# A vision tokenizer with attention and routed experts: the per-patch pixel sums read from a second, small load of the pixels

## The edit

The feats sums no longer read the image's own buffer. A new buffer `feats_pixels` has two slots of 128x1024 (512 KB each); each of the eight sums of an image has a load of its own into slot k % 2, and load k waits until sum k-2 (counted over images) is done. The sums run one image earlier than before: those of image t+2 in the tail of image t. The tail is put in another order on each engine: `turn_feats`, layer norm, `turn_qn` and `make_q` come ahead of the second pooling half, the stacking between the pooling steps, and the router behind the projection. The last image but one has a call of its own outside the loop (`after=False`: no further image to sum). Loads of the image's quarters no longer wait for the sums.

```diff
+            XF = sb(one, "feats_pixels", 2, PIX // QUARTERS)
...
+            FEATS = QUARTERS * CH
...
                 def load_quarter(t, q):
                     wait(sp, s_made, at(t, QUARTERS, q + 1 - QUARTERS))
-                    wait(sp, feats_summed, at(t, QUARTERS, q + 1 - QUARTERS))
...
+                def load_feats(t, ahead, steps):
+                    for k in steps:
+                        wait(sp, feats_summed, at(t, FEATS, ahead * FEATS + k - 1))
+                        sp.dma_start(XF[:, k % 2, :], x_img[ahead:][t, :, k % CH, k // CH * QP:(k // CH + 1) * QP]).then_inc(feats_loaded[k % 2], 16)
...
+                def load_image(t):
+                    for q in range(QUARTERS):
+                        load_quarter(t, q)
+                    if not isinstance(t, int) or t + 1 < NB: load_feats(t, 1, range(2, FEATS))
+                    if not isinstance(t, int) or t + 2 < NB: load_feats(t, 2, range(0, 2))
...
                 def turn_feats(t):
-                    wait(pe, feats_summed, at(t, QUARTERS, QUARTERS))
-                    wait(pe, s_taken, at(t, QUARTERS, 0))
+                    wait(pe, feats_summed, at(t, FEATS, FEATS))
+                    wait(pe, s_taken, at(t, QUARTERS, -1))
...
                 def turn_qn(t):
                     wait(pe, qn_ready, at(t, 1, 1))
+                    wait(pe, s_taken, at(t, QUARTERS, 0))
...
                     if T: score_pair(t, PAIRS - 1)
+                    if T and more: turn_feats(t + 1)
                     if B:
                         attn_out(a, 0)
                         attn_out(a, 1)
                     if T:
                         pool_pixels(t, range(0, 2))
                         turn_scores(t, 1, r)
-                        pool_pixels(t, range(2, 4))
+                        pool_pixels(t, range(2, 3))
+                        if more: turn_qn(t + 1)
+                        pool_pixels(t, range(3, 4))
                         turn_probs(t, 1)
+                        if more: make_q(t + 1)
                     if B: attn_final(a)
                     if T:
-                        if more: turn_feats(t + 1)
                         pool_pixels(t, range(4, 6))
-                        if more: turn_qn(t + 1)
-                        pool_pixels(t, range(6, 7))
-                        if more: make_q(t + 1)
-                        pool_pixels(t, range(7, 8))
+                        if more: stack_q(t + 1, range(0, 2))
+                        pool_pixels(t, range(6, 8))
                     if B: turn_h1(a)
                     if T:
                         aggregate(t, 0)
                         aggregate(t, 1)
-                    if B: router(a)
-                    if T:
-                        if more: stack_q(t + 1, range(0, 2))
+                        if more: stack_q(t + 1, range(2, 4))
                         project(t)
-                    if B: logits(a)
-                    if T and more: stack_q(t + 1, range(2, 4))
+                    if B:
+                        router(a)
+                        logits(a)
...
                     if T:
+                        if more: take_r(t + 1)
                         take_zs(t, range(0, 2))
                         exp_scores(t, 1)
-                        take_zs(t, range(2, 4))
-                        if more: take_r(t + 1)
+                        take_zs(t, range(2, 3))
+                        if more: take_qn(t + 1)
+                        take_zs(t, range(3, 4))
+                        if more: take_q(t + 1)
                         take_zs(t, range(4, 6))
-                        if more: take_qn(t + 1)
-                        take_zs(t, range(6, 7))
-                        if more: take_q(t + 1)
-                        take_zs(t, range(7, 8))
+                        if more: take_qs(t + 1, 0)
+                        take_zs(t, range(6, 8))
                     if B: take_h1(a)
-                    if T: take_agg(t)
-                    if B: take_router(a)
-                    if T and more:
-                        take_qs(t + 1, 0)
-                        take_qs(t + 1, 2)
-                    if B: exp_route(a, 0)
+                    if T:
+                        take_agg(t)
+                        if more: take_qs(t + 1, 2)
+                    if B:
+                        take_router(a)
+                        exp_route(a, 0)
...
+                def sum_feats(t, steps):
+                    for k in steps:
+                        wait(dve, feats_loaded[k % 2], at(t - 1, 16 * QUARTERS, 16 * (k // CH + 1)))
+                        wait(dve, r_turned, at(t, 1, 0))
+                        dve.tensor_reduce(R[:, k % CH, k // CH * LPQ:(k // CH + 1) * LPQ], XF[:, k % 2, :].rearrange(
+                            "p (l n) -> p l n", n=N2), AX.X, ALU.add).then_inc(feats_summed, 1)
...
                     if T:
                         take_scores(t, QUARTERS - 1)
-                        if more: sum_feats(t + 1, 0, 0)
+                        if more: stats_r(t + 1)
                         scale_scores(t, 1)
                     if B:
                         gate_out(a, 0)
                         gate_out(a, 1)
                     if T:
-                        if more:
-                            sum_feats(t + 1, 0, 1)
-                            sum_feats(t + 1, 1, 0)
+                        if more: norm_q(t + 1)
                         softmax_shift(t, 1)
-                        if more: sum_feats(t + 1, 1, 1)
+                        if after: sum_feats(t + 2, range(0, 1))
                         softmax_divide(t, 1)
-                        if more:
-                            sum_feats(t + 1, 2, 0)
-                            sum_feats(t + 1, 2, 1)
+                        if after: sum_feats(t + 2, range(1, 2))
                         take_probs(t, 1)
-                        if more:
-                            sum_feats(t + 1, 3, 0)
-                            sum_feats(t + 1, 3, 1)
-                    if B: add_attn(a)
-                    if T and more:
-                        stats_r(t + 1)
-                        norm_q(t + 1)
+                        if after: sum_feats(t + 2, range(2, 4))
+                        if more: q_low(t + 1)
                     if B:
+                        add_attn(a)
                         stats_attn(a)
-                        norm_u(a)
                     if T:
-                        if more:
-                            q_low(t + 1)
-                            take_qs(t + 1, 1)
+                        if after: sum_feats(t + 2, range(4, 5))
+                        if more: take_qs(t + 1, 1)
+                    if B: norm_u(a)
+                    if T:
+                        if after: sum_feats(t + 2, range(5, FEATS))
+                        if more: take_qs(t + 1, 3)
                         take_h0(t)
                         stats(H0, LH, amv, tstep, h0_var)
-                        if more: take_qs(t + 1, 3)
                         tstep.finish()
                     if B:
                         astep.finish()
                         softmax_logits(a)
...
                         pixel_rstd(t, 3)
+                        if more: feats_rstd(t + 1)
                         spread(t, 2)
                         spread(t, 3)
```

More of the change, by code:

```diff
@@ L125, in build @@
         setup_done = sem("setup_done")
-        feats_summed = sem("feats_summed")
+        feats_summed, feats_loaded = sem("feats_summed"), [sem(f"feats_pixels_loaded{i}") for i in range(2)]
         r_turned, r_taken, r_var, r_rstd = sem("r_turned"), sem("r_taken"), sem("r_var"), sem("r_rstd")
@@ L329, in move_splits @@
                             load_raw(i + RAW_SLOTS)
+                load_feats(0, 1, range(0, 2))
                 move_splits(range(0, SPLITS[0]))
+                load_feats(0, 1, range(2, 4))
                 load_quarter(1, 0)
+                load_feats(0, 1, range(4, 6))
                 move_splits(range(SPLITS[0], SPLITS[1]))
+                load_feats(0, 1, range(6, 8))
                 load_quarter(1, 1)
                 move_splits(range(SPLITS[1], SPLITS[2]))
+                load_feats(0, 2, range(0, 2))
                 load_quarter(1, 2)
                 load_quarter(1, 3)
+                load_feats(0, 2, range(2, FEATS))
+                load_feats(0, 3, range(0, 2))
                 move_splits(range(SPLITS[2], 3 * E6))
@@ L344, in _ @@
                 fill(1, 1)
-                for q in range(QUARTERS):
-                    load_quarter(2, q)
+                def load_image(t):
[3 more added lines that the diff above has]
+                    if not isinstance(t, int) or t + 2 < NB: load_feats(t, 2, range(0, 2))
+                load_image(2)
                 fill(2, 0)
-                for q in range(QUARTERS):
-                    load_quarter(3, q)
+                load_image(3)
                 fill(3, 1)
-                with sp.Fori(2, NB // 2) as j:
```

(37 more changed lines are left out.)

## The computation

```python
# x: (32 images, 256 channels, 64, 64); patches of 4x4 pixels: hw = 256 patches, n = 16 pixels each
reduce_feats = x.mean((3, 5)).reshape(b, c, hw).transpose(0, 2, 1)          # the "feats"
unf = ...                                                                   # (b, hw, n, c)
q = _ln(reduce_feats, ln_q_w, ln_q_b) @ Wq.T                                # the query chain
kv = _ln(unf, ln_kv_w, ln_kv_b) @ Wkv.T
attn = softmax(einsum('bhpd,bhpnd->bhpn', q * scale, k))                    # over the 16 pixels
aggre = einsum('bhpn,bhpnd->bhpd', attn, v)                                 # the pooling
h = reduce_feats + aggre @ proj_w.T + proj_b
h = _layernorm(h + attention(h))          # 8 heads over 256 tokens of an image, with a gate
h = _layernorm(h + experts(h))            # router, best 2 of 6 experts, three layers each
```

## Where the time went without the edit

| | |
|---|---|
| time, median of 3 (lowest, highest) | 3272.55 us (3268.5, 3273.16) |
| the profiled execution: time, span | 3268.4 us, 3265.8 us |
| TensorE (PE) busy, whole span | 2800.3 us, 86% |
| VectorE (DVE) busy | 2187.8 us, 67% |
| ScalarE (ACT) busy | 1442.2 us, 44% |
| GpSimd (POOL) busy | 1300.2 us, 40% |
| eight feats sums per image, x256 | 301.9 us, 1210 ns each |
| mean granted TensorE clock | 0.897 |

### Its profile

The page is one execution under the profiler, slowest core; times in us unless marked ns, Lnnn a source line. Parts: engine busy times, 40 slices in busy tenths (PEclk is TensorE's granted clock), DMA queues, the critical chain, the costliest instruction groups (busy, mean ns, idle before and its releaser), DMA issues. The chain is left out here.

```text
span 3265.8 us, 60333 instructions
## 1 busy us (share of the span) xinstructions
PE 2800.3 (86%) x19420; PEld 2505.0 (77%) x19420; DVE 2187.8 (67%) x5313; ACT 1442.2 (44%) x3197; POOL 1300.2 (40%) x1954
## 2 busy tenths in 40 slices
PE   3899998899989988988898899889899897799980
PEld 2888888888888888888887888778888785677770
DVE  4466776676666666677667766776677663677775
ACT  1244444444444444444444444444444442456553
POOL 2433333333333333333333333333333332355665
PEclk8688998899889988999889988998899887899995
DMA  5522222222222222222222222222122110677768
GB/s 181 181 93 79 78 78 78 78 78 78 78 78 78 78 78 78 78 78 78 78 78 78 78 78 78 78 78 78 66 89 78 64 61 11 239 268 263 268 216 320
DMA packets 122693, 354.63 MB, mean 109 GB/s; under 512 B 20256, under 2 KB 59680, under 8 KB 118304
## 3 DMA queue, kind: packets, MB, share of 16 engines
q1 hardware_dynamic: 94032, 308.07, 27.3%
q0 software_dynamic: 13248, 36.72, 2.9%
q10 hardware_dynamic: 15344, 9.00, 0.9%
HBM read 298.66 MB, written 110.76 MB: 125 GB/s over the span
## 5 line engine op out<-in xcount | busy, mean ns | idle before, releaser
L517 PEld LDWEIGHTS bank<-attn_spread,x_turned 128*128 128x128 f32 x4096 | 579.3, 228 | 16.0 <-POOL attn_spread L1320 7.0
L517 PE MATMUL bank<-attn_spread,x_turned 128*128 128x64 f32 x4096 | 580.9, 310 | 0.0
L708 ACT ACTIVATE score_weights_or_pooled<-bank 128x512 f32<-128x512 f32 x448 | 344.4, 824 | 469.9 <-PE bank L517 458.2
L487 PE MATMUL bank<-score_weights_or_pooled,x_image 128*128 128x64 f32 x4096 | 515.2, 271 | 0.0
L1011 DVE BATCH_NORM_STATS2 bn_pixels<-x_turned 128x6 f32<-128x256 f32 x1024 | 380.2, 415 | 187.0 <-ACT x_turned L708 176.0
L487 PEld LDWEIGHTS bank<-score_weights_or_pooled,x_image 128*128 128x128 f32 x4096 | 500.5, 194 | 0.0
L708 ACT ACTIVATE x_turned<-bank 128x512 f32<-128x512 f32 x512 | 306.1, 598 | 349.1 <-PE bank L476 344.8
L1320 POOL TENSOR_TENSOR attn_spread<-attn_scaled,pixel_token_mask 128x512 f32<-128x512 f32 x128 | 164.8, 1308 | 386.5 <-DVE attn_scaled L1049 386.5
L476 PE MATMUL bank<-ident,x_image 128*128 128x128 f32 x2048 | 312.4, 276 | 1.3 <-DVE score_weights_or_pooled L1005 1.3
L908 DVE TENSOR_REDUCE feats<-x_image 128x64 f32<-128x1024 f32 x256 | 301.9, 1210 | 15.0 <-DMA x_image<-in_x 9.1
L476 PEld LDWEIGHTS bank<-ident,x_image 128*128 128x128 f32 x2048 | 253.2, 146 | 34.9 <-issue 5.0
(11 more groups left out here) (264 smaller groups left out, 5565.5 us busy)
## 6 DMA issues: line engine op xcount, KB each, us to landing
x_image<-in_x SPq DMA_DIRECT2D x128, 1024.0 KB, 5.2
layer_weights<-expert_weights_split SPq DMA_DIRECT2D x111, 512.0 KB, 6.1
rows_by_expert<-spare_rows SPq DMA_DIRECT2D x206, 264.0 KB, 5.2
rows<-rows_by_expert SPq DMA_DIRECT2D x37, 528.0 KB, 7.0
sums<-expert_sums SPq DMA_DIRECT2D x8, 2048.0 KB, 23.2
expert_weights_split<-q_masked SPq DMA_DIRECT2D x18, 512.0 KB, 3.1
out_dram<-sums ACTq DMA_DIRECT2D x8, 1024.0 KB, 5.8
bias<-in_eb SPq DMA_DIRECT2D x37, 128.0 KB, 4.5
```

Source lines behind the costliest of these rows:

```text
L487: last = mm(banks[2 + q % 2][:, (g % GPQ) * SH:(g % GPQ + 1) * SH], pixels(c, g), G[:, c, g * LPG:(g + 1) * LPG, :], start=(c == 0), stop= ...
L517: last = mm(banks[i % 2][:, (g % GPQ) * SH:(g % GPQ + 1) * SH], XT[:, g, c * P:(c + 1) * P], A[:, g, :, :], start=True, stop=True)
L708: return act.activation(out, in_, ACT.Copy)
```

## Timing with the edit

Faster: a run takes 6.4% less time than it did.

| | before | after |
|---|---|---|
| time, median of 4 | 3270.53 us (3265.51 to 3273.16) | 3060.08 us (3059.95 to 3061.6) |
| ratio to before, 95% interval | 1 | 0.9359 (0.9343 to 0.9376) |
| span of the profiled execution | 3265.8 us | 3058.0 us |
| mean granted TensorE clock | 0.897 | 0.929 |

The change makes the kernel 6.4% faster: 210 us, where 66 had been forecast. The page of the kernel after: busy time of each engine, the group of the feats sums, and the DMA issues of the two loads of pixels (the quarters as in the earlier trace rows, and the new 512 KB loads).

A forecast was written before the change was run, and what follows sets the result against it. TensorE's waits in tail and head, and the clock they lower, were taken as the bound; of 3.7 us per image, 2.2 was taken since VectorE sets h0. Over 30 images 66 us: 3206 us, range 3150 to 3262.

The forecast's parts named there:

- the tail's waits bound the kernel: TensorE, the busiest engine, idles 7.67 us of a 78.78 us image, mostly at tail and head; filling waits gains time.
- the query chain (transpose, product with Wq, stacking) would fill them: In the tail, the chain fills TensorE's wait for the softmax; take_probs comes about 0.8 us earlier.
- One image taken as typical: In the loop, one steady image of 78.78 us, TensorE working 71.11, stood for all; 2.2 us gained over 30 images.
- the most that could be had: Per image, 3.7 us could be had, of which the forecast took 2.2 because VectorE sets when h0 comes.
- 2.3 had been counted: TensorE idle time per image: 1.1 us for turn_feats's sum wait, 0.5 for the qn transpose, 0.68 for a copy.
- the copy that leaves the end of the tail: One q_stacked copy, 0.68 us, leaves the stretch from h0 to the copies of G, where TensorE waits 2.97 us.
- The clock, priced at 1.4 us per image: After a 1.33 us wait the clock is 0.58 over 3.40 us; holding it through attn_final gains 1.4 us.
- The two-slot buffer holds VectorE back and sets when h0 comes: Load k+2 starts after sum k; 512 KB lands in 3.7 us, 4.9 per pair of sums, eighth ending just ahead of h0.
- The start was said to stay as it is: Before the loop, the start was to keep its time, as were the expert stage and final norm.

## Review

### Why the prediction was right on the direction and wrong on the size

**The main cause.** The pixel sums are made one image ahead, and with them the next image's layer norm on VectorE moves ahead of the softmax. That takes away TensorE's waits in the tail (1.0 to 2.6 us for the sums, 1.3 for the softmax), and with the waits the stretches at 1.2 GHz that followed them. Four images went from 331.09 to 300.38 us: 13.8 us of idle time (3.5 per image) and 16.9 us of busy time (4.2 per image) with the same 2163 matmuls. That the waits are what costs the clock is shown by a run of the old kernel with useless transposes in the two waits and no chain shortened: it took 3172.41 us in place of 3268.94, 3.4 us per image less although the transposes themselves take 3.6. It still lacks 4.2 us per image to the changed kernel (79.3 against 75.1), which has shorter chains and no transposes to run. That the order around the sums decides is shown by two more runs: with the early sums and the rest of the chain left late the kernel took 3464.08 us, and with layer norm put ahead of the softmax again on VectorE and GpSimd (besides it, only one copy of the stacked queries moved, behind the last sums) 3094.29.

**That the tail's waits bound the kernel, and that the query chain (transpose, product with Wq, stacking) would fill them: right.** The transpose of qn and the product with Wq now stand where TensorE waited, and the transposed probabilities and the attention's last product follow with no idle time.

**One image taken as typical: the step that failed.** The forecast read one window of 78.78 us and priced all images by it. Windows between the same marks last 79.11, 78.78, 85.82 and 87.37 us, over and over, and the mean of 29 images is 82.86. The window that was read is the shortest. The slow ones hold the larger prize: a wait of 2.64 us for the sums, and 12 us and more at half rate behind it. Against the mean the change is worth 7.7 us per image where 2.2 was forecast: 4.1 of the missing 5.5 us are the choice of the image.

**Against the image that was read, the change is worth 78.8 - 75.1 = 3.7 us.** That is the figure which the forecast listed as the most that could be had, but the agreement is luck. The 3.7 us measured have the cost of the two-slot buffer inside; with the slots loaded once (below) the images last 72.5 us, 6.3 less than the one that was read. And the parts differ: idle time fell from 7.67 to 4.69 us, by 3.0 where 2.3 had been counted, and busy time by 0.7 (71.11 to 70.43) where the clock had been given 1.4. Of the parts of the idle time, the copy that leaves the end of the tail was to shorten the wait at the next image's head by 0.68 us; that wait went from 2.97 to 2.84 only, as h0 now waits for the last sum, and to 1.20 with the slots loaded once.

**The clock, priced at 1.4 us per image: mis-sized.** Over four images it measured 16.9 / 4 = 4.2 us of busy time per image, for the same reason: the forecast saw one short drop to 0.58 over 3.4 us, not the long ones. In the third image of the four the rows at 0.50 cover 12 us; half of that is 6 us, and the image is 7.0 us longer than the first. The Trainium skill, TensorE: Matmul & The Clock Gate, part 1, states that the throttled state is the default and that activity releases it, with 1.2 and 2.4 GHz as the two levels; the traces here agree in the levels (0.50 and 1.00) and in that work in the waits keeps the high one (a clock of 0.97 with filler transposes against 0.91). They do not show activity releasing it promptly: TensorE was busy without a gap for those 12 us at 0.50.

**The two-slot buffer holds VectorE back and sets when h0 comes: right, but its price was too low.** A 512 KB load landed in 4.3 us (forecast 3.7), four of the eight sums wait 1.6 to 2.0 us each, and h0, the projection plus the feats, comes 1.9 us after the projection's end. With the slots loaded once, so that the sums run in full but over the same pixels for every image and the result is that of other data, the kernel took 2954.21 us in place of 3060.08: 2.6 us per image, where the forecast had charged 1.5, 21 us at the start and 10 in the last two images. Even with that cost h0 comes 3.1 us earlier in the image than before.

**The start was said to stay as it is: wrong by 16 us.** TensorE's first matmul begins at 39.24 instead of 33.24 us, released by the last setup load. It does so too in the run with the slots loaded once, which has just the first two of the new loads, which fits that these two share the DMA engines with the setup, but no run without them was made. The rest is the first image, where VectorE waits 25.9 us for feats loads, which stand in one queue with the weight stores: with the slots loaded once the first image's mark came 20.8 us earlier. The stages behind the loop stayed the same (0.5 us).

### What to carry to other kernels

Measure several iterations before pricing one: where the clock reacts to waits, a steady loop can have iterations of different lengths, and the mean is what a change is paid in. A wait of TensorE costs its own length and what the clock takes from the work behind it; filling the waits with useless transposes is a quick experiment that shows the second part, net of the transposes' own time (here 96 us, against 210 us for the change). Where data is made one iteration ahead and its producer waits for loads, the work that others wait for must not stand behind it on that engine: the same early sums gave 3464 or 3060 us by the order around them, and even the bad order took 3132 us, less than before, once the sums had no loads to wait for.

### What the runs showed of the hardware that was not expected

The lengths in the loop before repeat in fours, 78.8, 80.1, 85.8 and 86.4 us, from the third image to the end of the loop, for the same instructions. Two images in a row of which the second waits 1.5 us longer for the sums (2.64 against 1.12) differ by 7.0 us in length (78.78 and 85.82 us from the first matmul of G to that of the next image): a wait of 1.33 us was followed by 3.4 us at 0.58 in one, and in the next by work at full speed, a wait of 2.64 us and 12 us at 0.50. TensorE was busy without a gap in those 12 us and stayed at 1.2 GHz. Why the pattern takes just four images was not tried.

The mean clock does not rank the kernels: over four images it is 0.97 in the old kernel with filler transposes (3172 us) and 0.95 in the changed one (3060 us). The least was lost with the slots loaded once, 1.00 over one whole image, where TensorE waits 1.20 us at the head. A buffer with more slots, which could bring part of those 106 us back with the right data, was not tried.
